# One core, four interleaved streams of a transformer stack: another order of the same pieces on every engine, with PSUM banks read from a table

### What is the reference?

```python
# block 0, tokens x [128, 64, 128], context ctx of the same shape, cond [128, 128]
nx = layer_norm(x)
evidence = softmax((nx @ Wq) @ (ctx @ Wk).T * H ** -0.5) @ (ctx @ Wv)
combined = concat([nx, evidence, cond])
probs = softmax(combined @ router_W + router_b)
routed = sum over 3 experts of probs * (silu(combined @ e_w1 + e_b1) @ e_w2 + e_b2)
g = sigmoid(silu(combined @ gate_w1 + gate_b1) @ gate_w2 + gate_b2)
x = x + g * (routed @ out_w + out_b)
# blocks 1, 2, 3: 16 heads of 8, modulation by cond, rotary positions in block 3
x = x + gate_sa * attention(modulate(norm(x)))              # "s"
x = x + cross_attention(norm(x), ctx)                       # "x"; masked in block 1
x = x + gate_ff * (gelu(modulate(norm(x)) @ fc1) @ fc2)     # "m"; blocks 1 and 2 with gates
```

### Which lines change?

PLACES holds new positions for the pieces on all engines. A second table, SPOTS, names the bank or the two banks of each PSUM tile and visit; the constructor reads it, and the rule that picked banks is gone, with the costs that only it used. The eight banks become one PSUM tensor [128, 8, 512] in place of four pairs, and a two-bank tile is a view with one more dimension [128, 2, 512]; the score and exponent instructions address it in that form. In every row the k-th number belongs to visit k. The diff, with 8 of the 251 rows of PLACES and 2 of the 93 rows of SPOTS:

```diff
-PE_MM, PE_TURN, PE_SCORES, PE_MIX = 0.45, 0.12, 1.07, 1.915
-ACT_256, ACT_BIAS, ACT_SBUF, ACT_1024, ACT_VALUES, ACT_MODULATE, ACT_TABLE = 0.275, 0.365, 0.46, 0.915, 0.75, 1.17, 1.3
-POOL_ADD = 0.75
-DVE_256, DVE_PTR, DVE_1024, DVE_SMALL, DVE_TWO, DVE_STATS, DVE_APPLY = 0.345, 0.4, 1.2, 0.16, 0.95, 0.615, 0.515
-HOP, TO_PE_HOP, PE_HOP, SAME_HOP, LEAD = 0.12, 0.16, 0.2, 0.1, 11.5
+PE_MM, PE_TURN, PE_SCORES, PE_MIX, ACT_256, ACT_BIAS, ACT_SBUF, ACT_1024, ACT_VALUES, ACT_MODULATE, POOL_ADD, DVE_256, DVE_PTR, DVE_1024, DVE_SMALL, DVE_STATS, DVE_APPLY = 0.432, 0.109, 0.956, 1.801, 0.275, 0.365, 0.46, 0.915, 0.79, 1.17, 0.72, 0.345, 0.4, 1.2, 0.16, 0.615, 0.515
 PLACES = {
...
-    "ap0": "15 25 35 36 975 994 1080 1133 1980 1997 2070 2134 2985 3004 3075 3137 3987 4005 4084 4144 4991 5010 5094 5146 5995 6016 6097 6153 7000 7016 7106 7155",
+    "ap0": "4 11 19 32 986 1000 1064 1096 1987 2008 2061 2115 2981 2998 3079 3141 3997 4023 4035 4146 5002 5010 5103 5130 6011 6012 6100 6157 6995 7022 7117 7162",
-    "nT0": "22 26 38 44 980 1002 1084 1137 1992 2007 2078 2145 2994 3012 3088 3143 3996 4009 4096 4155 4998 5017 5107 5153 6005 6024 6103 6160 7005 7020 7109 7166",
+    "nT0": "25 35 41 50 987 1001 1086 1123 1988 2011 2080 2133 2995 3006 3112 3142 3998 4024 4068 4147 5003 5014 5104 5151 6019 6028 6101 6158 7011 7024 7118 7163",
-    "ap1b": "282 326 358 413 1278 1333 1359 1417 2276 2334 2365 2425 3282 3341 3373 3430 4291 4344 4375 4426 5294 5349 5376 5432 6300 6352 6383 6438 7300 7351 7384 7439",
+    "ap1b": "277 324 350 408 1272 1324 1353 1406 2253 2314 2349 2413 3274 3319 3361 3415 4266 4333 4361 4419 5300 5335 5377 5433 6283 6342 6372 6428 7293 7342 7384 7428",
-    "nT1b": "290 329 361 418 1288 1340 1360 1419 2291 2340 2369 2427 3295 3345 3375 3432 4294 4349 4377 4436 5299 5353 5385 5434 6309 6360 6387 6439 7308 7360 7388 7440",
+    "nT1b": "296 332 356 423 1290 1336 1362 1422 2289 2342 2367 2427 3293 3342 3370 3429 4278 4343 4374 4432 5304 5352 5378 5434 6299 6353 6392 6444 7307 7353 7385 7443",
-    "ap2c": "357 406 428 509 1366 1418 1436 1517 2366 2417 2433 2524 3372 3419 3439 3524 4373 4422 4444 4529 5382 5433 5447 5531 6384 6434 6453 6529 7386 7431 7450 7533",
+    "ap2c": "366 399 436 497 1354 1405 1420 1518 2357 2399 2448 2530 3355 3407 3426 3507 4363 4411 4441 4527 5376 5413 5452 5539 6365 6419 6463 6522 7370 7415 7473 7537",
-    "nT2c": "360 416 437 510 1369 1420 1443 1528 2368 2426 2450 2527 3379 3431 3448 3527 4378 4423 4451 4532 5384 5443 5450 5543 6390 6440 6458 6552 7394 7432 7463 7541",
+    "nT2c": "386 417 437 519 1388 1421 1444 1538 2369 2421 2449 2574 3372 3427 3445 3520 4393 4431 4455 4558 5384 5432 5453 5542 6388 6442 6464 6576 7418 7441 7474 7580",
-    "ap3b": "819 857 899 926 1824 1872 1897 1927 2827 2861 2910 2931 3829 3867 3912 3939 4837 4874 4914 4940 5838 5874 5919 5944 6844 6884 6925 6946 7840 7878 7918 7943",
+    "ap3b": "809 855 871 925 1824 1849 1894 1927 2825 2859 2874 2938 3828 3872 3912 3935 4837 4882 4904 4939 5838 5873 5904 5940 6839 6869 6921 6946 7841 7883 7919 7942",
-    "nT3b": "823 861 900 930 1828 1877 1905 1933 2832 2866 2911 2939 3834 3873 3913 3943 4839 4879 4918 4945 5844 5879 5920 5949 6849 6888 6926 6951 7843 7880 7919 7950",
+    "nT3b": "822 866 883 929 1825 1866 1895 1933 2826 2869 2910 2939 3830 3873 3913 3940 4838 4883 4905 4940 5841 5883 5916 5946 6847 6884 6924 6952 7842 7884 7920 7947",
...
+}
+SPOTS = {
+    "in": "0 1 2 3 3 3 1 0 1 0 0 0 6 7 5 5 7 6 6 0 5 4 0 4 0 1 3 3 2 3 6 6",
+    "1s s 0": "01 23 01 23 67 45 23 01 23 01 45 67 67 45 01 23 67 01 01 23 01 45 01 67 01 45 67 45 23 23 45 01",
+    "1s pT 0": "01 23 23 23 67 45 01 01 01 23 01 67 67 45 45 23 01 01 67 23 01 45 23 67 45 01 23 45 23 67 45 01",
...
 }
@@ -396,58 +476,23 @@
 
     def __init__(self, pieces):
         self.order = {e: [] for e in ("pe", "act", "dve", "pool", "sp")}
-        self.where, self.before, self.begin = {}, {}, {}
-        ends = {}
-        free = {e: 0.0 for e in self.order}
-        bank_free, holder = [0.0] * BANKS, [None] * BANKS
-        table = EXP_TABLE
+        self.where, self.before = {}, {}
+        holder = [None] * BANKS
+        seen = set()
         places = {kind: [int(p) for p in text.split()] for kind, text in PLACES.items()}
+        spots = {kind: text.split() for kind, text in SPOTS.items()}
         for p in sorted(pieces, key=lambda p: places[p.name[1]][p.name[0] - GI]):
-            start = free[p.engine]
-            for a in p.after:
-                start = max(start, ends[a][1] + self.hop(ends[a][0], p.engine))
-            banks = self.pick(p.takes, bank_free, start)
-            assert banks is not None, "no bank comes free"
-            for b in banks:
-                start = max(start, bank_free[b] + (TO_PE_HOP if holder[b] else 0.0))
-            if p.table is not None and p.table != table:
-                start += ACT_TABLE
-                table = p.table
-            ends[p.name] = p.engine, start + p.cost + p.lag
-            self.begin[p.name] = start
-            free[p.engine] = start + p.cost
+            assert all(a in seen for a in p.after), p.name
+            seen.add(p.name)
             self.order[p.engine].append(p)
-            at = 0
             for name, n in p.takes:
-                mine = banks[at:at + n]
-                at += n
-                self.where[name] = mine[0]
+                mine = [int(b) for b in spots[" ".join(str(k) for k in name[1:])][name[0] - GI]]
+                assert len(mine) == n
+                self.where[name] = mine
                 self.before[name] = sorted({holder[b] for b in mine if holder[b]})
                 for b in mine:
-                    holder[b], bank_free[b] = name, float("inf")
-            for name in p.gives:
-                for b in range(BANKS):
-                    if holder[b] == name:
-                        bank_free[b] = start + p.cost
-        assert len(ends) == len(pieces), "pieces are missing"
-        self.span = max(free.values())
-
-    @staticmethod
-    def hop(source, engine):
-        return (SAME_HOP if engine in ("act", "dve") else 0.0) if source == engine else PE_HOP if source == "pe" else TO_PE_HOP if engine == "pe" else HOP
-
-    @staticmethod
-    def pick(takes, bank_free, start):
-
-        left, out = list(range(BANKS)), []
-        for _, n in takes:
-            spots = [range(b, b + n) for b in range(0, BANKS, n) if all(c in left and bank_free[c] < float("inf") for c in range(b, b + n))]
-            if not spots:
-                return None
-            spot = min(spots, key=lambda r: (max(max(bank_free[b] for b in r), start), n == 1 and bank_free[r[0] ^ 1] < float("inf"), r[0]))
-            out += spot
-            left = [b for b in left if b not in spot]
-        return out
+                    holder[b] = name
+        assert len(seen) == len(pieces), "pieces are missing"
 
 
 def build(nc, io, known):
@@ -461,8 +506,8 @@
         def sem(name):
             return ctx.enter_context(nc.semaphore(name))
 
-        pair = [ctx.enter_context(nc.psum_tensor(f"pair{i}", [128, 1024], F32)) for i in range(BANKS // 2)]
-        bank = [pair[i // 2][:, i % 2 * 512:i % 2 * 512 + 512] for i in range(BANKS)]
+        psum = ctx.enter_context(nc.psum_tensor("psum", [128, BANKS, 512], F32))
+        bank = [psum[:, i, :] for i in range(BANKS)]
 
 
         konst = sb("konst", [128, NK])
@@ -766,10 +811,11 @@
             return tile(name)
 
         def tile(name):
-            return bank[plan.where[name]]
+            return bank[plan.where[name][0]]
 
         def two_banks(name):
-            return pair[plan.where[name] // 2]
+            a, b = plan.where[name]
+            return psum[:, a:b + 1:b - a, :]
 
         attentions = ["1s", "1x", "2s", "2x", "3s", "3x"]
 
@@ -839,8 +885,7 @@
                     tok = (2 * p + b2) * S
                     for r in range(RG):
                         rows, b = slice(32 * r, 32 * r + 32), two_banks((G.n, tag, "s", r // 2))
-                        a = r % 2 * 512 + p * 256
-                        ins = pe.matmul(b[64 * b2:64 * b2 + 64, a:a + 256].rearrange("q (j k) -> q j k", j=JH),
+                        ins = pe.matmul(b[64 * b2:64 * b2 + 64, r % 2, p * 256:p * 256 + 256].rearrange("q (j k) -> q j k", j=JH),
                                         G.qT[rows, tok:tok + S], G.km[rows, :, tok:tok + S], start=True, stop=True)
                         if p == 1 and b2 == 1 and r % 2:
                             ins.then_inc(*tick("pe", ("mm", (G.n, tag, "s", r // 2))))
@@ -854,8 +899,8 @@
                 for rr in range(2):
                     for jj in range(2):
                         a = p * 256 + jj * 128
-                        t = (4 * p + 2 * rr + jj) * 128
-                        ins = pe.transpose(b[:, t:t + 128], G.ss[:, 2 * c + rr, a:a + 128], ident)
+                        t = (2 * rr + jj) * 128
```

(13 more changed lines are left out.)

### What did one profiled run look like?

One profiled execution on the slowest core, in us unless ns is written; L12 is line 12 of the kernel. 1 busy time (PEld: TensorE's weight loads), 2 busy tenths in 40 slices (PEclk: granted clock), 3 DMA queues, 4 the chain that ended last, 5 costly groups with the idle time before them and its releaser, 6 DMA issues.

```text
span 2536.5 us, 83608 instructions
## 1 busy us (share of the span) xinstructions
PE 2339.6 (92%) x34460; PEld 1827.4 (72%) x34460; DVE 2005.6 (79%) x4525; ACT 1806.5 (71%) x4161; POOL 683.9 (27%) x804
## 2 busy tenths in 40 slices
PE   3989999999999999989999999989999899998998
PEld 3867777777776777767777676866778677786776
DVE  4688877979688896887967889687886888768786
ACT  2667776776767767687676876768767677676776
POOL 0043212332123222332313322133221332214322
PEclk9999999999999999999999999999999999999999
DMA  7100001000000000000010000100001000010000
GB/s 141 30 13 12 8 21 31 14 11 10 25 28 16 8 10 29 24 13 9 10 33 21 17 7 8 39 15 17 9 11 33 21 15 7 10 35 7 11 7 14
DMA packets 81043, 50.58 MB, mean 20 GB/s; under 512 B 26848, under 2 KB 75936, under 8 KB 80672
## 3 DMA queue, kind: packets, MB, share of 16 engines
q1 hardware_dynamic: 72160, 45.20, 6.3%
q10 hardware_dynamic: 8512, 0.03, 0.2%
HBM read 28.31 MB, written 4.29 MB: 13 GB/s over the span
## 4 chain that ended last, share of the span: by engine, by line
PE 64%; ACT 17%; DVE 8%; POOL 5%; issue 4%; DVEq 0%; POOLq 0%; ACTq 0%
PE pair L815 14%; PE pair L858 9%; PE pair L792 9%; PE pair L843 6%; PE pair L874 6%; PE pair L879 5%; POOL wide L943 4%; PE pair L952 3%; ACT wide L989 3%; PE pair L893 3%; PE pair L826 3%; ACT xn L961 3%; ACT wide L1403 2%; DVE mx L1055 2%; DVE wide L1057 2%
## 5 line engine op out<-in xcount | busy, mean ns | idle before, releaser
L1031 POOL TENSOR_SCALAR km<-kT,konst 128x256 f32<-128x256 f32 x384 | 357.3, 943 | 759.5 <-ACT kT L903 422.2
L989 ACT ACTIVATE wide<-pair 128x1024 f32<-128x1024 f32 x384 | 389.3, 1021 | 143.4 <-PE pair L858 141.0
L943 POOL TENSOR_SCALAR wide<-x,mv,rstd 128x128 f32<-128x128 f32 x256 | 206.4, 813 | 831.7 <-ACT rstd L926 760.0
L1055 DVE TENSOR_REDUCE mx<-pair 128x16 f32<-128x1024 f32 x320 | 389.1, 1216 | 43.3 <-PE pair L843 40.9
L858 PE MATMUL pair<-konst,wide 128*128 128x128 f32 x3072 | 404.5, 277 | 8.8 <-DVE wide L1057 5.6
L1057 DVE TENSOR_TENSOR wide<-pair,mx 128x1024 f32<-128x1024 f32 x320 | 391.9, 1225 | 10.9
L858 PEld LDWEIGHTS pair<-konst,wide 128*128 128x128 f32 x3072 | 349.3, 142 | 65.6 <-DVE wide L1057 22.1
L961 ACT ACTIVATE xn<-pair,table 128x64 f32<-128x64 f32 x896 | 287.1, 405 | 77.1 <-PE pair L952 76.1
L843 PE MATMUL pair<-km,qT 32*64 32x256 f32 x6144 | 219.8, 390 | 35.4 <-ACT wide L989 8.4
L1085 DVE TENSOR_TENSOR x<-pair,x 128x256 f32<-128x256 f32 x320 | 133.7, 420 | 124.4 <-PE pair L889 41.6
L874 PE MATMUL pair<-wide,vb 128*32 128x64 f32 x12288 | 211.4, 220 | 10.2 <-ACT wide L989 7.6
(11 more groups left out here) (222 smaller groups left out, 4539.8 us busy)
## 6 DMA issues: line engine op xcount, KB each, us to landing
km<-kT SPq DMA_DIRECT2D x384, 32.0 KB, 1.8
wide<-probs_by_expert SPq DMA_DIRECT2D x32, 256.0 KB, 2.9
x<-in_x_dram SPq DMA_DIRECT2D x32, 128.0 KB, 2.6
ctx<-in_ctx_dram SPq DMA_DIRECT2D x32, 128.0 KB, 2.3
wide<-probs_by_expert SPq DMA_DIRECT2D x32, 128.0 KB, 3.3
out_dram<-x SPq DMA_DIRECT2D x32, 128.0 KB, 1.8
w0e<-in_L_xcond_e_w_dram SPq DMA_DIRECT2D x4, 384.0 KB, 5.4
w1fc<-in_L_xcond_fc_w_dram SPq DMA_DIRECT2D x2, 256.0 KB, 5.6
```

The source lines that it names most:

```text
L943: pool.tensor_scalar(out[:, t, :], x[:, t, :], mv[:, t, 0:1], rstd[:, t:t + 1], ALU.subtract, ALU.mult)\
L989: act.activation(G.pT[:, :, 4 * c:4 * c + 4, :].rearrange("k p h q -> k p (h q)"), two_banks(name)[:].rearrange("k (p n) -> k p n", p=2), ...
L1031: pool.tensor_scalar(G.km[:, j, :], G.kT[:], konst[:, K_OWN + j:K_OWN + j + 1], None, ALU.mult)\
L1055: dve.tensor_reduce(top, heads(s), AX_X, ALU.max).then_inc(*tick("dve", ("max", G.n, tag, c)))
```

### How fast was the old version?

| | |
|---|---|
| device time, median of 3 | 2538.8 us (2538.22 to 2539.72) |
| span of the profiled execution | 2536.5 us |
| TensorE busy (matmul) | 2339.6 us, 92% |
| VectorE busy | 2005.6 us, 79% |
| ScalarE busy | 1806.5 us, 71% |
| GpSimd busy | 683.9 us, 27% |
| chain that ended last | PE 64%, ACT 17%, DVE 8%, POOL 5%, issue 4% |
| mean granted TensorE clock | 0.993 of full speed |

### Faster or slower?

The edit saved 1.8% of the run time.

The kernel after takes 2496.04 us (2491.72 to 2497.88, 4 runs) against 2539.26 us (2538.22 to 2541.39): ratio 0.9821, 95% interval 0.981 to 0.9833, so 43 us or 1.8% faster. The profiled execution took 2497.88 us, its span is 2496.1 us.

What follows compares the result with a forecast made beforehand. TensorE was taken to bound the kernel, busy for 2339.56 of 2537 us. Taking off 29 us of GpSimd waits and some 10 us of others, and giving back about 9, gave 2538.8 - 30 = 2509 us, range 2468 to 2548.

Steps and rivals of the forecast that it cites:

- Two thirds of the GpSimd wait: TensorE's waits before turning normalized tiles, 42.9 us in 57 waits: about two thirds, 29 us, taken off.
- other waits: TensorE's waits for modulated tiles (12.1 us) and for exponents that release banks (8.4 us): some 10 us taken off.
- 9 us given back: Where earlier pieces delay others in the same queue: about 9 us of the gain lost.
- The matmul time stays: On TensorE: no piece removed or added, so an order can win only about 158 us of idle time.
- The reason given: Between apply and turn: GpSimd needs about two times 813 ns of other TensorE work; the new positions give more.
- sixteen gaps of before: Old gaps between apply and turn, first four visits of 2c, 1b, 3b and 0; for 2c 3, 10, 9, 1.
- The strongest way to the other side: TensorE waiting for bank holders: 0.3 us on some 100 two-bank takes eats 30 us, twice gives about 2570; slower 0.22.
- The new form of the PSUM view: Instructions addressing PSUM with one more dimension: same elements covered, so they were given their old durations.

### Why was the prediction right?

**The main cause.** The new order removes TensorE's waits for the normalization that GpSimd applies: 42.9 us in 57 waits before, 6.3 us in 13 after, where all of TensorE's idle time fell from 196.9 to 166.8 us and the span from 2536.5 to 2496.1. It is shown and not only argued. With half of that apply left out from the second round of visits on, and the old order and banks untouched, the kernel took 2495.3 us; the change itself took 2496.0; the new order with half of the apply left out took 2494.0. Two remedies for one wait do not add.

**The sum.** The forecast was 2509 us, 30 us of gain; 43 us were measured, in the range of 2468 to 2548. Three terms were off. Two thirds of the GpSimd wait, 29 us, were taken off, and 36.6 went. Another 10 us were expected from other waits, with 9 us given back, so 1 us less; what came is that all other idle time grew by 36.6 - 30.1 = 6.5 us, ScalarE's exponents before the product of probabilities and values among it (7.6 to 14.3 us). These two errors, 7.6 and 7.5 us, cancel, and that is luck. What is left is the third, TensorE's busy time.

**"The matmul time stays" was wrong.** The prediction held that the idle time is all that an order can win. TensorE's busy time fell by 10.3 us with the same matmuls, at a mean granted clock of 0.995 instead of 0.993. That term was missing. An estimate from these two clocks: the share that was not granted is 0.007 of 2536.5 us and 0.005 of 2496.1 us, 17.8 and 12.5 us, so some 5 of the 10.3 us lie in the clock. Where the rest lies is open. In the kernels that wait more, busy time is longer at a lower clock: 2321.6 us at 0.999 (new order, half of the apply left out), 2361.7 at 0.985 (old order, the turns of normalized tiles later), 2374.2 at 0.975 (new order, turns earlier), 2479.4 at 0.952 (new order, other banks). A wait can so be paid twice, as idle time and as slower matmuls behind it.

**The reason given was too simple.** The prediction counted the places between a tile's apply on GpSimd and its turn on TensorE in the list, and argued that more of them hide GpSimd's latency of two instructions, 2 x 0.81 us. (Four of its sixteen gaps of before were misread: those of block 0 are 7, 1, 3, 8 and not 7, 9, 13, 9, and one of block 1 is 3 and not 2. This changes nothing in the sum.) By the costs in the kernel after, the products between the two did grow from a mean of 1.28 to 2.91 us. But a gap in the list is no measure of time, since the list only orders each engine's own pieces. In block 0 the gaps after the first four visits hardly grew, as the prediction says, and 13 of these 28 are a single place in the new order; still TensorE's waits for that apply went from 6.0 to 0.0 us by the trace.

Nor is more distance enough. Moving 115 turns later in the old order, with only what had to follow, cut the wait to 8.9 us and made the kernel 85 us slower: the products behind the turn then waited for the copied tile. In the new order, where the other pieces have moved too, the positions of the turns are needed all the same: with 80 of them pulled forward the wait was 97.3 us and the kernel took 2635.1 us. Which of the other moves in the new order make it work was not taken apart.

**The strongest way to the other side** was that the new banks make TensorE wait. It did not come, by the trace: the stalls that only a bank explains went from 20.6 to 15.1 us. The danger was real, and a bad table costs far more than the 30 to 60 us at which it was priced: with the new order and banks chosen by a rule that prefers half-occupied pairs, those stalls were 315 us and the kernel took 2966 us. The bank table is a condition of the gain and not its source, since with the old banks and half of the apply left out the kernel gained as much.

**The new form of the PSUM view** was rightly given no price: the exponent took 1021 ns before and 1022 after, the subtraction 1225 and 1224.

### What carries over to other kernels?

When one engine is busy for nine tenths of the span, list its waits by the releaser, and price the largest by shortening the releaser's instruction with nothing else moved. Here that was worth 44.6 us, and the new order, which took away the same wait, 43 us. It prices that one wait and not all that an order could win.

Be wary of repairing such a wait by moving one piece of a chain in a queue that runs strictly in order. Here the next piece of the chain inherited it, and the kernel became 85 us slower.

An order and its buffer assignment belong together: one order took 2496 us with its own table of banks and 2966 us with another. Price a change of either with the other in view.

### What did the runs show of the hardware?

TensorE's clock fell behind a short wait. TensorE in the kernel before, in order of time (start, us, engine, line and operation, then in brackets the idle time before and its releaser):

```profile
1390.53 0.66 PE L952 MATMUL pair<-konst,wide 128*128 128x128 f32 x4 [2.27 <-POOL wide L943]
1391.12 0.69 PE L826 MATMUL pair<-w1kv,cT 128*64 128x64 f32 x16
```

and TensorE's busy time (instructions), its granted clock, DMA share and GB/s in the stretches around it:

```profile
1380.00:1392.00 12.00, 9.24 (x230) 1.00 0.01 4
1392.00:1399.00 7.00, 6.24 (x48) 0.51 0.00 0
1399.00:1411.00 12.00, 10.80 (x205) 1.00 0.01 3
```

In the 12 us ahead of the fall the engine was idle for 2.76 us, 2.27 of them in one wait for GpSimd. Then it ran for almost 7 us at the lower of its two levels (a granted share of 0.51, so 1.2 GHz instead of 2.4). The Trainium skill ("TensorE: Matmul & The Clock Gate", section "HAM oscillation — how this bites in real kernels") says that waits for a DMA between bursts of matmuls bring the clock back to its lower level, and the waits that it describes are longer than this one. This trace agrees on the fall, but shows it behind a wait of 2.27 us; the measurement decides.

ScalarE loads its function tables more often in the new order, in a kernel that became faster all the same. The largest of their groups, before and after:

```profile
L898 ACT ACT_TABLE_LOAD x93 | 119.3, 1283 | 11.1 <-PEq L757 9.5
```

```profile
L943 ACT ACT_TABLE_LOAD x106 | 136.0, 1283 | 11.3 <-PEq L802 9.5
```

With the smaller groups there are 202 loads before and 227 after; 25 x 1.283 = 32.1 us is the whole rise of ScalarE's busy time, from 1806.5 to 1838.0 us. Whether these loads cost TensorE time was not tested: its waits for ScalarE's exponents before the product of probabilities and values rose from 7.6 to 14.3 us, and the loads may have a part in that. The Trainium skill ("ScalarE: Activation LUTs", section "What ACT_TABLE_LOAD costs") gives about 1283 ns for a load, and both traces agree.
